# Layer norms of a five-layer attention kernel: epsilon on VectorE, the power on GpSimd, and two fused passes in place of four

**Profile.** One profiled execution on the slowest core, in us unless ns is written; L12 is line 12 of the kernel. 1 busy time (PEld: TensorE's weight loads), 2 busy tenths in 40 slices (PEclk: granted clock), 3 DMA queues, 4 the chain that ended last, 5 costly groups with the idle time before them and its releaser, 6 DMA issues. The chain is left out here.

```text
span 674.4 us, 16199 instructions; the slowest of 8 cores (664.1 to 674.4 us)
## 1 busy us (share of the span) xinstructions
PE 579.4 (86%) x6380; PEld 277.9 (41%) x6380; DVE 524.4 (78%) x1014; ACT 468.1 (69%) x639; POOL 162.6 (24%) x341
## 2 busy tenths in 40 slices
PE   4788757999999998998999989879998898989981
PEld 3554423333454444354544435523345443543331
DVE  6487596999878769796889798658995789799804
ACT  3469414788768686767876876738865878678880
POOL 2546201053333520011010272343010320011001
PEclk9799766999999999899999999978999999999996
DMA  4244997300056710048001013853049010000000
GB/s 112 83 144 68 181 267 113 49 1 4 2 172 100 146 74 2 1 58 140 2 1 51 2 74 103 161 66 123 26 59 146 3 50 2 2 1 10 1 2 8
DMA packets 12565, 44.04 MB, mean 65 GB/s; under 512 B 1206, under 2 KB 6328, under 8 KB 12362
## 3 DMA queue, kind: packets, MB, share of 16 engines
q0 software_dynamic: 5440, 29.84, 23.7%
q1 hardware_dynamic: 6764, 12.23, 6.5%
q10 hardware_dynamic: 288, 0.95, 0.4%
HBM read 27.67 MB, written 15.04 MB: 63 GB/s over the span
## 5 line engine op out<-in xcount | busy, mean ns | idle before, releaser
L1507 DVE TENSOR_REDUCE part_max<-work 128x1 f32<-128x512 f32 x576 | 359.4, 682 | 54.7 <-PE work L1214 51.6
L1344 ACT ACTIVATE probs<-work 128x1024 f32<-128x1024 f32 (+2 forms) x344 | 333.9, 1017 | 76.1 <-PE work L1132 69.8
L1151 PE MATMUL out_bank<-probs,vx 128*9 128x256 f32 (+2 forms) x2752 | 185.9, 385 | 4.1 <-issue 2.9
L1214 PE MATMUL work<-kx,qx 51*128 51x512 bf16 (+5 forms) x928 | 162.7, 328 | 9.3 <-DVE part_max L1507 3.0
L1132 PE MATMUL work<-qx,kx 51*128 51x256 bf16 (+3 forms) x1312 | 120.0, 276 | 21.7 <-ACT probs L1344 10.0
L1214 PEld LDWEIGHTS work<-kx,qx 51*128 51x128 bf16 (+1 forms) x928 | 47.5, 94 | 115.5 <-issue 64.2
L1151 PEld LDWEIGHTS out_bank<-probs,vx 128*9 128x9 f32 (+1 forms) x2752 | 58.0, 90 | 79.4 <-issue 39.5
L1132 PEld LDWEIGHTS work<-qx,kx 51*128 51x128 bf16 (+3 forms) x1312 | 53.7, 96 | 80.4 <-ACT probs L1344 31.3
L1731 POOL CAST max_part<-neg_max 128x8 bf16<-128x8 f32 x40 | 7.9, 198 | 240.6 <-DVE neg_max L1521 200.6
L1363 ACT CAST qx<-work 3x512 bf16<-3x512 f32 x80 | 45.8, 572 | 12.9 <-PE work L1253 11.5
L1173 PE MATMUL work<-q_part,pick_q 128*128 128x256 bf16 x240 | 32.1, 297 | 9.4 <-DVE q_part L1537 7.8
(11 more groups left out here) (147 smaller groups left out, 551.6 us busy)
## 6 DMA issues: line engine op xcount, KB each, us to landing
kx<-k_parts POOLq DMA_DIRECT2D x12, 1200.8 KB, 17.4
k_parts<-k_part POOLq DMA_DIRECT2D x6, 1200.8 KB, 6.3
k_parts<-k_part POOLq DMA_DIRECT2D x6, 800.5 KB, 6.2
ctx_n<-in_ctxT_dram SPq DMA_DIRECT2D x5, 800.5 KB, 7.1
k_parts<-k_part POOLq DMA_DIRECT2D x6, 400.2 KB, 3.1
w_rest<-in_w_rest_dram SPq DMA_DIRECT2D x2, 930.0 KB, 12.2
phi<-in_mask_dram SPq DMA_DIRECT2D x2, 800.5 KB, 6.6
ctx_n<-in_ctx_dram SPq DMA_DIRECT2D x2, 768.0 KB
```

Source lines behind the costliest of these rows:

```text
L1151: last = nc.tensor.matmul(out_bank[HEAD_SUMS * h4:HEAD_SUMS * h4 + VW, seen], vx[k, j.b][0:m, tl, 4 * quad + h4, :], probs[0:m, slot, a, p ...
L1214: return nc.tensor.matmul(o_, qx[j.b][half, pair, 128 * i:128 * i + 128], kx[k, j.b][half, pair, at:at + n], start=start, stop=stop, tile_ ...
L1344: nc.scalar.activation(prob, score, ACT.Exp).then_inc(probs_ready.sem, 1)
L1507: nc.vector.tensor_reduce(part_max[:, slot - 2, h4, i, c:c + 1], s[:], AX_X, ALU.max).then_inc(free, 1)
```

**Old kernel.**

- time, median of 3 runs: 677.42 us (676.24 to 678.58)
- the profiled execution: 676.23 us
- its span on the slowest core: 674.4 us (cores: 664.1 to 674.4)
- PE busy: 579.4 us, 86%
- DVE busy: 524.4 us, 78%
- ACT busy: 468.1 us, 69%
- POOL busy: 162.6 us, 24%
- mean granted TensorE clock of the slowest core: 0.952

**Computes.**

```python
def _layernorm(x, g, b):
    mu = jnp.mean(x, axis=-1, keepdims=True)
    var = jnp.mean((x - mu) ** 2, axis=-1, keepdims=True)
    return (x - mu) * jax.lax.rsqrt(var + EPS) * g + b

sa = _mha(tgt, tgt, ...)
x = _layernorm(tgt + sa, ln1_g, ln1_b)
ca = _mha(x, src, ...)
x = _layernorm(x + ca, ln2_g, ln2_b)
ff = jax.nn.relu(x @ ff_w1 + ff_b1) @ ff_w2 + ff_b2
x = _layernorm(x + ff, ln3_g, ln3_b)
```

**Modification.** VectorE adds epsilon itself, in the `ln` task, and then writes (x - mean) * scale row to the output tile in one pass per query tile. These passes need nothing of GpSimd, which has only the power left. The `nl` task then is one pass per query tile, times `rstd` plus shift row. The costs by which the scheduler orders the tasks are changed with it.

```diff
     if name[:2] == "ln":
-        return [("dve", 1.0), ("pool", 1.15)]
+        return [("dve", 1.4), ("pool", 1.0)]
     if name[:2] == "nl":
-        return [("dve", 1.6)]
+        return [("dve", 0.6)]
...
                         nc.vector.bn_aggr(mean_var[b][:, s, i, :], stats[b][:, s, i, :]).then_inc(post_v.sem, 1)
+                    V(dve, j, name + ".a1")
+                    nc.vector.tensor_scalar(var_eps[b][:, s, :], mean_var[b][:, s, :, 1], eps, None, ALU.add).then_inc(post_v.sem, 1)
+
+                    for i in range(QT):
+                        nc.vector.scalar_tensor_tensor(out=y[:, i, :], in0=x[:, i, :], scalar=mean_var[b][:, s, i, 0:1], in1=gain,
+                                                       op0=ALU.subtract, op1=ALU.mult).then_inc(post_v.sem, 1)
                 elif name[:2] == "nl":
...
                     dve.wait_ge(post_g.sem, post_g.at((j, name + ".r")))
                     for i in range(QT):
-                        nc.vector.tensor_scalar(y[:, i, :], x[:, i, :], mean_var[b][:, s, i, 0:1], rstd[b][:, s, i:i + 1],
-                                                ALU.subtract, ALU.mult).then_inc(post_v.sem, 1)
-                    V(dve, j, name + ".n1")
-                    nc.vector.tensor_tensor(y[:], y[:], both(gain), ALU.mult).then_inc(post_v.sem, 1)
-                    V(dve, j, name + ".g")
-                    nc.vector.tensor_tensor(y[:], y[:], both(shift), ALU.add).then_inc(post_v.sem, 1)
+                        V(dve, j, f"{name}.c{i}")
+                        nc.vector.scalar_tensor_tensor(out=y[:, i, :], in0=y[:, i, :], scalar=rstd[b][:, s, i:i + 1], in1=shift,
+                                                       op0=ALU.mult, op1=ALU.add).then_inc(post_v.sem, 1)
...
                     s = "ABC".index(name[2])
-                    V(pool, j, name + ".a1")
-                    apart(pool)
-                    nc.gpsimd.tensor_scalar(var_eps[b][:, s, :], mean_var[b][:, s, :, 1], norm[(j.p, name)][2], None, ALU.add)\
-                        .then_inc(post_g.sem, 1)
-                    pool.wait_ge(post_g.sem, post_g.at((j, name + ".v")))
+                    V(pool, j, name + ".v")
                     nc.gpsimd.tensor_tensor(rstd[b][:, s, :], var_eps[b][:, s, :], half_neg[:], ALU.pow).then_inc(post_g.sem, 1)
```

More of the change, by code:

```diff
@@ L645, in vector_steps @@
     if name[:2] == "ln":
-        return [name + x for x in (".s0", ".s1", ".a0", ".a1")]
+        return [name + x for x in (".s0", ".s1", ".a0", ".a1", ".v", ".c0", ".c1")]
     if name[:2] == "nl":
-        return ["ln" + name[2] + x for x in (".n0", ".n1", ".g", ".b")]
+        return ["ln" + name[2] + x for x in (".b0", ".b1")]
     if name == "ff":
@@ L863, in build @@
         post_v = Signal(sem("post_v"), [(a[1], x) for a in ORDER["dve"] for x in vector_steps(a)])
-        post_g = Signal(sem("post_g"), [(a[1], x) for a in tasks("lnA", "lnB", "lnC", on="pool") for x in (a[0] + ".v", a[0] + ".r")])
+        post_g = Signal(sem("post_g"), [(a[1], x) for a in tasks("lnA", "lnB", "lnC", on="pool") for x in (a[0] + ".r",)])
         phi_begun = Signal(sem("phi_begun"), [a[1] for a in tasks("phik1")])
@@ L932, in norm_input @@
                 return last_of(j, "ff")
-            return {1: "lnB.b", 2: "res", 4: "la1"}[j.p]
+            return {1: "lnB.b1", 2: "res", 4: "la1"}[j.p]
         def prev_job(j):
@@ L1063, in _ @@
                 elif name == "out":
-                    wait_apart(sp, post_v.sem, post_v.at((j, "lnC.b")))
+                    wait_apart(sp, post_v.sem, post_v.at((j, "lnC.b1")))
                     sp.dma_start(out[j.b].rearrange("(i q) d -> q i d", q=128), ya[j.b][:]).then_inc(out_stored, 16)
@@ L1274, in _ @@
                     if name == "tX":
-                        V(pe, j, "lnA.b")
+                        V(pe, j, "lnA.b1")
                         src = ya[j.b]
                     else:
-                        V(pe, j, {0: "lnA.b", 1: "lnC.b", 2: "lnC.b", 3: "b2"}[j.p])
+                        V(pe, j, {0: "lnA.b1", 1: "lnC.b1", 2: "lnC.b1", 3: "b2"}[j.p])
                         src = (x_nat, ya, ya, x_nat)[j.p][j.b]
@@ L1582, in _ @@
                 elif name[:2] == "ln":
-                    x = norm_io(j, name)[0][b]
+                    x, y = (z[b] for z in norm_io(j, name))
                     s = "ABC".index(name[2])
+                    gain, _, eps = norm[(j.p, name)]
                     V(dve, j, norm_input(j, name))
@@ L1591, in _ @@
                         nc.vector.bn_aggr(mean_var[b][:, s, i, :], stats[b][:, s, i, :]).then_inc(post_v.sem, 1)
+                    V(dve, j, name + ".a1")
[3 more added lines that the diff above has]
+                                                       op0=ALU.subtract, op1=ALU.mult).then_inc(post_v.sem, 1)
                 elif name[:2] == "nl":
                     name = "ln" + name[2]
-                    x, y = (z[b] for z in norm_io(j, name))
+                    y = norm_io(j, name)[1][b]
                     s = "ABC".index(name[2])
-                    gain, shift, _ = norm[(j.p, name)]
+                    shift = norm[(j.p, name)][1]
                     dve.wait_ge(post_g.sem, post_g.at((j, name + ".r")))
                     for i in range(QT):
-                        nc.vector.tensor_scalar(y[:, i, :], x[:, i, :], mean_var[b][:, s, i, 0:1], rstd[b][:, s, i:i + 1],
-                                                ALU.subtract, ALU.mult).then_inc(post_v.sem, 1)
-                    V(dve, j, name + ".n1")
-                    nc.vector.tensor_tensor(y[:], y[:], both(gain), ALU.mult).then_inc(post_v.sem, 1)
-                    V(dve, j, name + ".g")
-                    nc.vector.tensor_tensor(y[:], y[:], both(shift), ALU.add).then_inc(post_v.sem, 1)
+                        V(dve, j, f"{name}.c{i}")
+                        nc.vector.scalar_tensor_tensor(out=y[:, i, :], in0=y[:, i, :], scalar=rstd[b][:, s, i:i + 1], in1=shift,
+                                                       op0=ALU.mult, op1=ALU.add).then_inc(post_v.sem, 1)
                 elif name == "load_ctxn" and b == 0:
```

**Outcome.** Run time went down by 0.69%.

The kernel after takes 674.62 us (median; lowest 670.60), the kernel before, timed anew beside it, 679.31 us (lowest 676.24). The ratio is 0.9931, with a 95% interval from 0.9912 to 0.9949. That is 4.7 us less, between 3.5 and 6.0. The profiled executions lie closer together, at 675.7 and 676.23 us, because that of the kernel before was its fastest; so times are taken from the ratios, and the traces are used for where it went.

What follows compares the result with a forecast made beforehand. Most of the span was taken as held by unchanged work, with score maxima keeping VectorE busy 359.4 us. Savings of 1.8 (end), 3 (first norm) and 0.6 (rest) sum to 5.4 us, giving 672 us, range 665 to 680.

Steps and rivals of the forecast that it cites:

- The stall at the first norm: First norm of batch 0: shift pass took 5.12 us instead of 0.42; about 5.5 us could come back, 3 us counted.
- A collision of the feared kind: The new order may meet GpSimd elsewhere; for this only half to two thirds of about 5.5 us was counted.
- the last passes would escape the long stall: First norm of batch 0: its last passes, close behind the power, escape the stall; then about 5.5 us come back.
- The two norms at the end: End of span, uncovered: two fused passes (0.61 us) stand behind the power instead of 1.55 us; 0.9 us each, 1.8 us.
- The norms that other work covers: Most of the span, where the two batches cover each other's norms: 0.6 us for the rest.
- The new order, the way to the other side: Reordered queues make VectorE passes stall on GpSimd or a chain slip behind maxima: 681 us with one new stall; slower, chance 0.2.

**Why the prediction was right, and where its terms were not.**

The prediction was 672 us, 5.4 us less than before; measured were 4.7 us less (ratio 0.9931, 0.9912 to 0.9949). The main cause of the measured gain is the first norm of the first batch. Its shift pass, held for 5.12 us by GpSimd's key splits, no longer stalls, and the cross maxima begin 2.85 us earlier in the mean of the cores. With only this norm in the new form the kernel took 675.31 us against 679.36 (ratio 0.9928, 0.9905 to 0.9951). The second cause, not much smaller, is the end of the span: 2.3 us shorter up to the store, 2.0 us up to the last instruction. The two places were forecast rightly. That the sum came within 0.7 us is in part luck: one term had the right size for the wrong reason, one was too small, and one was not there at all.

- **The stall at the first norm.** The prediction put about 5.5 us on it and credited 3, because the new order might meet GpSimd elsewhere. The credit was nearly right and its ground was not: this is luck. The first transpose comes 6.1 us earlier in the traces. What caps the gain is another input of the same step, which the prediction did not name: the cross keys, spread by a transfer issued before the norm. Their last rows land 16.2 us after the statistics (mean of the cores, 14.9 to 18.6); before, the first cross scores started at 19.2 us, so about 3 us of slack was all there was, and now they start 0.09 us after that landing on every core. A collision of the feared kind did come, a query pass of 1.99 us instead of 0.42, but it costs nothing while the keys are awaited: the query rows stand 14.1 us after the statistics, and the last key rows land on no core before 14.9.
- **Why the stall went.** The prediction hoped that the last passes would escape the long stall. With the new form in the old order they ended before GpSimd's run of six splits began. With the old form in the new order, all four passes are there and the stall is gone too, since the shift pass falls into a pause of GpSimd. So the stall hangs on when a pass starts. The old one missed the pause by hundredths of a microsecond, and starting 0.4 us earlier it fits in. Fewer passes are one way out, not the only one. No run moved GpSimd's splits and nothing else.
- **The two norms at the end.** 1.8 us were predicted, 2.3 us are in the traces up to the store (11.68 us instead of 13.99 from the last output projection on) and 2.0 us up to the last instruction, and with these two norms alone the kernel took 676.75 us against 679.36 (0.9947, 0.9928 to 0.9966). The term was too small because it left the way to the power as it was: 0.51 us between statistics and power before, 0.28 us after, in each norm.
- **The norms that other work covers.** A gain of 0.6 us was put on them. The thirteen other norms alone gave 1.0000 (0.9973 to 1.0027): nothing that can be told from zero. VectorE's maxima of 359 us stand where they stood.
- **The new order, the way to the other side.** With the old form in the new order the kernel took 680.40 us against 679.36 (1.0032, 0.9997 to 1.0067), although its first cross scores come 2.65 us earlier; it loses that again in the middle of the span. With the new form the two orders are alike: 0.9937 (0.9905 to 0.9969) in the old, 0.9931 in the new. So the danger was there, and with the new form no measured time shows it. Which wait costs the old form its gain in the new order was not settled.

Start and end are 4.9 us in the traces of the kernel after. With the first norm and the last two in the new form the kernel took 675.88 us against 678.70, a gain of 3.3 us (1.4 to 5.2). The first norm alone was timed at 4.9 us less (3.3 to 6.5), which does not reach down to its 2.9 us in the trace, and together with the 3.6 us of the last two alone it would make 8.5. No run explains this. That each of the two places gains, the timings show; how much each gives rests on the traces.

**What to carry to other kernels.**

Before an instruction that takes ten times its usual time is put down to its own work, look at what the engine beside it did in those microseconds; here a pass that started 0.4 us earlier, or a different split of the work, undid a stall of 4.7 us, where thirteen shorter norms gained nothing. When a stall on a chain is removed, look up when the other inputs of the next step arrive: the gain ends there (2.85 us of 6.1). When single changes are timed at a few tenths of a per cent, time them together as well: here the parts added up to 8.5 us and both at once gave 3.3. A shorter chain counts where nothing covers it, at the start and the end, and there also the hops between engines are to be counted.

**What the runs showed of the hardware.**

A VectorE pass that reads two SBUF operands was held through six GpSimd instructions on end: 5.12 us instead of 0.42, on all eight cores (5.10 to 5.12). Each time it ended 0.28 us after the last of them. In the kernel after, the first pass on the new queries was held in the same way: 1.98 to 2.00 us instead of 0.42, and it too ended 0.28 us after the last of the splits on all eight cores. Other such passes under GpSimd's splits were slowed, not held for long: with the new form in the old order, a fused pass of the first norm took 0.98 to 1.03 us instead of 0.34. A pass with one operand in PSUM and one in SBUF took its usual 0.69 us under the same splits, and a two-operand pass took its usual 0.42 us while GpSimd only issued a transfer (66.46 us in the kernel before, the scale pass of the first norm).

The Trainium skill, page "SBUF — State Buffer", section "SBUF: two separate sides", says that VectorE and GpSimd share a pair of ports under an "exclusive lock, not a bandwidth split", which concerns, besides others, VectorE passes with two SBUF inputs against a GpSimd instruction that reads SBUF, and that whichever starts first has it for the whole instruction. The traces agree that the loser stops (5.12 us) and that a pass with one PSUM input is free (0.69 us). They go further in one point: the pass was passed over by six instructions in a row, not by one, and its record begins 0.40 us before that of the first of them (66.92 and 67.32). Whether a record begins where the pass first has its ports, no trace shows.

On both slowest cores TensorE's granted clock fell within the long idle time and was low behind it. The windows of the slowest core of the kernel before, with the granted clock as PEclk (busy us and instructions of each engine before it):

```profile
66.00:72.00 6.00, 0.00 (x0) 0.00 (x0) 5.93 (x4) 1.68 (x2) 5.86 (x9) 0.88 1.02 131
72.00:76.50 4.50, 4.31 (x20) 3.17 (x20) 0.64 (x2) 2.90 (x5) 0.46 (x1) 0.50 0.99 117
```

And the same for the slowest core of the kernel after:

```profile
75.60:80.80 5.20, 0.00 (x0) 0.00 (x0) 0.00 (x0) 0.68 (x2) 0.00 (x0) 0.85 1.00 188
80.80:86.40 5.60, 5.52 (x40) 1.52 (x40) 3.97 (x7) 0.37 (x1) 0.00 (x0) 0.53 0.99 164
```

Before, the time at the lower level (0.50, 1.2 GHz) fell on the query chain behind the stall, on all eight cores. After, on this core, the idle time and the low clock behind it come with the first cross scores instead, and two score matmuls take 0.61 us instead of 0.39. But only on two more cores is the granted clock below full within 3 us of the first cross scores; on the other five it is 1.00. So the idle time was moved and shortened, and a part of its price moved with it on three cores of eight.
